# Expert tiles of a conv and mixture-of-experts block: the first layers of both experts on the two 64-row halves of TensorE

### What is the reference?

```python
def _L0_ffn_ref(x, Wg, bg, W1, b1, W2, b2):      # x: tokens of D=64 channels; E=8, H=256
    xf = x.reshape(-1, D)
    gate_logits = xf @ Wg + bg
    top_w, top_i = jax.lax.top_k(gate_logits, 2)
    top_w = jax.nn.softmax(top_w, axis=-1)
    w_dense = jnp.sum(jax.nn.one_hot(top_i, E, dtype=xf.dtype) * top_w[..., None], axis=1)
    out = jnp.zeros_like(xf)
    for e in range(E):
        h = jax.nn.gelu(xf @ W1[e] + b1[e], approximate=False)
        out = out + w_dense[:, e:e + 1] * (h @ W2[e] + b2[e])
    return out.reshape(B, L, D)
...
x = x + _L0_conv_ref(_ln_c(x), ...)
t = _to_tokens(x)
t = t + _L0_ffn_ref(_ln_t(t), ...)
x = _from_tokens(t, x)
```

### What does the change do?

- The turning reads the loaded token rows directly: for each block of 128 tokens, two full fp32 matmuls with the tokens as weights (128 x 64) and the identity as moving operand write the same 64 channels to both column halves, PSUM partitions 0-63 and 64-127. The rounding on ScalarE and the subtraction in SBUF on VectorE go.
- VectorE rounds the turned tile from PSUM to `tok_hi` and takes the rest from PSUM to `tok_lo` (two operations of 128 x 384, where there was one of that size and one of 128 x 192).
- The first layers take three fp32r products (high x high, high x low weights, low x high weights) for each expert and each half of the hidden size, of 64 rows each: the lower expert on rows 0-63, the upper one on rows 64-127, issued alternately to two PSUM banks. There are 12 matmuls a tile with 64 rows of weights, where there were 8 with 128 rows.
- The packs are cut in two DRAM tensors: first layers without the doubled rows (64 x 512 words, 128 KiB an expert) and second layers with the biases (128 x 131 words, 65.5 KiB an expert). A tile has four weight DMAs instead of two.
- TensorE turns tile t+1 before it turns tile t-2 back.

```diff
-PACK = 643
-PACK_LO, PACK_W2, PACK_B1, PACK_B2 = HID, 2 * HID, 2 * HID + 2 * C, 2 * HID + 2 * C + 2
+FIRST = 2 * HID
+SECOND = 2 * C + 3
+SECOND_B1, SECOND_B2 = 2 * C, 2 * C + 2
 GATE_COLS = C + E
...
             sp.wait_ge(w_lo, 2)
-            parts = packs.rearrange("e p n -> p e n")
-            for at, part in ((0, w1_hi[:, :].bitcast(F32).rearrange("p (e n) -> p e n", e=E)),
-                             (PACK_LO, w1_lo[:, :].bitcast(F32).rearrange("p (e n) -> p e n", e=E)),
-                             (PACK_W2, w2_s[:, :, :].rearrange("p (e b) d -> p e (b d)", e=E)),
-                             (PACK_B1, b1_s[:, :].rearrange("p (e b) -> p e b", e=E)),
-                             (PACK_B2, b2_s[:, :].unsqueeze(2))):
-                sp.dma_start(parts[:, :, at:at + part.shape[2]], part,
+            first_parts = firsts.rearrange("e c n -> c e n")
+            second_parts = seconds.rearrange("e p n -> p e n")
+            for at, src in ((0, w1_hi), (HID, w1_lo)):
+                sp.dma_start(first_parts[:, :, at:at + HID],
+                             src[0:C, :].bitcast(F32).rearrange("p (e n) -> p e n", e=E)).then_inc(packed, 16)
+            for at, src in ((0, w2_s[:, :, :].rearrange("p (e b) d -> p e (b d)", e=E)),
+                            (SECOND_B1, b1_s[:, :].rearrange("p (e b) -> p e b", e=E)),
+                            (SECOND_B2, b2_s[:, :].unsqueeze(2))):
+                sp.dma_start(second_parts[:, :, at:at + src.shape[2]], src,
                              allow_slow_non_contiguous=True).then_inc(packed, 16)
...
+        wfirst = [sb(f"wfirst{i}", [P, FIRST]) for i in range(WT)]
+        wsecond = [sb(f"wsecond{i}", [P, 2, SECOND]) for i in range(WT)]
+        tok_hi = [sb(f"tok_hi{i}", [P, N], F32R) for i in range(2)]
+        tok_lo = [sb(f"tok_lo{i}", [P, N], F32R) for i in range(2)]
         hid = [sb(f"hid{i}", [P, N]) for i in range(8)]
...
                     sp.wait_ge(first_out, t - WT + 1)
                     sp.wait_ge(second_out, t - WT + 1)
                 for i, expert in enumerate((lower, upper)):
-                    sp.dma_start(pack[t % WT][:, i, :], packs[bass.ds(expert, 1), :, :]
+                    sp.dma_start(wfirst[t % WT][C * i:C * (i + 1), :], firsts[bass.ds(expert, 1), :, :]
+                                 .rearrange("u p n -> (u p) n")).then_inc(pack_in[t % WT], 16)
+                    sp.dma_start(wsecond[t % WT][:, i, :], seconds[bass.ds(expert, 1), :, :]
                                  .rearrange("u p n -> (u p) n")).then_inc(pack_in[t % WT], 16)
 
             def load_base(d):
...
 
         @block.scalar
         def _(act):
-            def take_high(t):
-                act.wait_ge(xt_in[t % XT], (t // XT + 1) * 16)
-                if t >= PT:
-                    act.wait_ge(turned, t - PT + 1)
-                nc.scalar.activation(pair[t % PT][:, :, 0, :], xt[t % XT][:, :, 0:C], ACT.Copy).then_inc(high, 1)
-
             def gelu(t, hb):
                 n = t * 4 + hb
                 act.wait_ge(h_done, n + 1)
                 if t >= 2:
                     act.wait_ge(y_done, t - 1)
-                e, blk = hb // BLK, hb % BLK
+                blk, e = hb // 2, hb % 2
                 nc.scalar.activation(hid[n % 8][:, :], h_ps[n % HT][:, 0:N], ACT.Gelu,
-                                     bias=pack[t % WT][:, e, PACK_B1 + blk:PACK_B1 + blk + 1]).then_inc(gelu_done, 1)
+                                     bias=wsecond[t % WT][:, e, SECOND_B1 + blk:SECOND_B1 + blk + 1]
+                                     ).then_inc(gelu_done, 1)
 
             def first(t):
                 act.wait_ge(y_done, t + 1)
                 if t >= 2:
                     act.wait_ge(back, t - 1)
                 nc.scalar.activation(ysb[t % 2][0:C, :], y_ps[t % 2][0:C, 0:N], ACT.Identity,
-                                     bias=pack[t % WT][0:C, 0, PACK_B2:PACK_B2 + 1]).then_inc(first_out, 1)
-
-            for t in range(3):
-                take_high(t)
+                                     bias=wsecond[t % WT][0:C, 0, SECOND_B2:SECOND_B2 + 1]).then_inc(first_out, 1)
+
             for t in range(TILES + 2):
                 if t >= 2:
                     first(t - 2)
                 for hb in range(4):
                     if t < TILES:
                         gelu(t, hb)
-                    if hb == 0 and t + 3 < TILES:
-                        take_high(t + 3)
 
         @block.tensor
         def _(pe):
             def turn(t):
-                pe.wait_ge(low, t + 1)
-                pe.wait_ge(high, t + 1)
+                pe.wait_ge(xt_in[t % XT], (t // XT + 1) * 16)
                 if t >= 1:
-                    pe.wait_ge(tok_done, t)
+                    pe.wait_ge(low, t)
                 for j in range(TILE_BLOCKS):
-                    mm = nc.tensor.transpose(x_ps[:, P * j:P * (j + 1)],
-                                             pair[t % PT][:, j, :, :].rearrange("p a c -> p (a c)").bitcast(F32),
-                                             ident[:, :])
+                    for e in range(2):
+                        mm = nc.tensor.matmul(x_ps[C * e:C * (e + 1), P * j:P * (j + 1)],
+                                              xt[t % XT][:, j, 0:C], ident[:, :], start=True, stop=True)
                 mm.then_inc(turned, 1)
 
-            def hidden(t, hb):
-                n = t * 4 + hb
-                if hb == 0:
-                    pe.wait_ge(tok_done, t + 1)
-                    pe.wait_ge(pack_in[t % WT], (t // WT + 1) * 2 * 16)
-                if n >= HT:
-                    pe.wait_ge(gelu_done, n - HT + 1)
-                e, blk = hb // BLK, hb % BLK
-                for at, last in ((0, False), (PACK_LO, True)):
+            def hidden(t, blk):
+                n = t * 4 + 2 * blk
+                if blk == 0:
+                    pe.wait_ge(high, t + 1)
+                    pe.wait_ge(pack_in[t % WT], (t // WT + 1) * 4 * 16)
+                if n + 1 >= HT:
+                    pe.wait_ge(gelu_done, n + 2 - HT)
+                for lot, (at, tok) in enumerate(((0, tok_hi), (HID, tok_hi), (0, tok_lo))):
+                    if blk == 0 and lot == 2:
+                        pe.wait_ge(low, t + 1)
                     cols = slice(at + P * blk, at + P * (blk + 1))
-                    mm = nc.tensor.matmul(h_ps[n % HT][:, 0:N], pack[t % WT][:, e, cols].bitcast(F32R),
-                                          tok[t % 2][:, :], start=not last, stop=last)
-                mm.then_inc(h_done, 1)
+                    for e in range(2):
+                        rows = slice(C * e, C * (e + 1))
+                        mm = nc.tensor.matmul(h_ps[(n + e) % HT][:, 0:N], wfirst[t % WT][rows, cols].bitcast(F32R),
+                                              tok[t % 2][rows, :], start=lot == 0, stop=lot == 2)
+                        if lot == 2:
+                            mm.then_inc(h_done, 1)
 
             def outputs(t):
                 pe.wait_ge(gelu_done, t * 4 + 4)
...
                     pe.wait_ge(second_out, t - 1)
                 for blk in range(BLK):
                     for e in range(2):
-                        at = PACK_W2 + C * blk
-                        mm = nc.tensor.matmul(y_ps[t % 2][C * e:C * (e + 1), 0:N], pack[t % WT][:, e, at:at + C],
-                                              hid[(t * 4 + BLK * e + blk) % 8][:, :],
+                        at = C * blk
+                        mm = nc.tensor.matmul(y_ps[t % 2][C * e:C * (e + 1), 0:N], wsecond[t % WT][:, e, at:at + C],
+                                              hid[(t * 4 + 2 * blk + e) % 8][:, :],
                                               start=blk == 0, stop=blk == BLK - 1)
                 mm.then_inc(y_done, 1)
...
             turn(0)
             for t in range(TILES + 2):
                 if t < TILES:
-                    for hb in range(4):
-                        hidden(t, hb)
+                    for blk in range(BLK):
+                        hidden(t, blk)
+                if t + 1 < TILES:
+                    turn(t + 1)
                 if 0 <= t - 2 < TILES:
                     turn_back(t - 2)
-                if t + 1 < TILES:
-                    turn(t + 1)
                 if 0 <= t - 1 < TILES:
                     outputs(t - 1)
 
         @block.vector
         def _(dve):
-            def take_low(t):
-                dve.wait_ge(high, t + 1)
-                nc.vector.tensor_tensor(pair[t % PT][:, :, 1, :], xt[t % XT][:, :, 0:C],
-                                        pair[t % PT][:, :, 0, :].bitcast(F32), ALU.subtract).then_inc(low, 1)
-
-            def take_turned(t):
+            def take(t):
                 dve.wait_ge(turned, t + 1)
                 if t >= 2:
                     dve.wait_ge(h_done, (t - 1) * 4)
-                nc.vector.tensor_copy(tok[t % 2][:, :], x_ps[:, 0:N]).then_inc(tok_done, 1)
```

(44 more changed lines are left out.)

### What did one profiled run look like?

How to read it: one execution, slowest core, us unless ns; L and a number is a source line. 1 busy time by engine, 2 the same in 40 slices (tenths; PEclk the granted TensorE clock), 3 DMA queues, 4 the chain that set the end, 5 groups by cost and what they waited for, 6 DMA issues and landing times. The chain is left out here.

```text
span 2376.2 us, 34530 instructions
## 1 busy us (share of the span) xinstructions
PE 1942.4 (82%) x10208; PEld 1200.4 (51%) x10208; DVE 1504.7 (63%) x2687; ACT 840.5 (35%) x1540; POOL 937.1 (39%) x977
## 2 busy tenths in 40 slices
PE   4992988998899989999899994307899889899955
PEld 2761444444555545555455554305666666566644
DVE  2541665665878878888778786534566655666634
ACT  2441111111213212222232223205666666666720
POOL 6000000000225341343504437763777777777750
PEclk7995999998989999999999995557999999999976
DMA  7768777777787777777777743227888888888749
GB/s 231 158 134 189 177 199 179 179 191 182 194 202 202 198 204 204 203 201 195 202 199 213 194 115 109 62 87 206 253 249 249 252 250 247 245 247 250 236 136 360
DMA packets 291482, 474.19 MB, mean 200 GB/s; under 512 B 120156, under 2 KB 196059, under 8 KB 268327
## 3 DMA queue, kind: packets, MB, share of 16 engines
q1 hardware_dynamic: 254023, 426.85, 66.2%
q0 software_dynamic: 28832, 30.65, 4.6%
q10 hardware_dynamic: 8448, 14.58, 1.8%
HBM read 392.67 MB, written 81.93 MB: 200 GB/s over the span
## 5 line engine op out<-in xcount | busy, mean ns | idle before, releaser
L954 POOL DMA_INDIRECT token_rows<-gate_rows,gate_index x392 | 411.4, 1049 | 977.8 <-DVE gate_index L1273 864.2
L1153 DVE TENSOR_TENSOR prod<-z_ps,r_all 119x896 f32<-119x896 f32 x512 | 544.5, 1083 | 177.2 <-PE z_ps L1066 150.3
L1485 POOL DMA_INDIRECT mixed<-exp_mix,exp_xt x474 | 485.3, 1024 | 215.3 <-issue 139.0
L1070 PE MATMUL z_ps<-xq,band 112*119 112x448 f32 x1024 | 440.3, 567 | 43.1 <-DVE prod L1153 42.9
L1508 ACT ACTIVATE exp_hid<-exp_h_ps,exp_pack 128x384 f32<-128x384 f32 x632 | 332.0, 580 | 27.4 <-PE exp_h_ps L1552 26.0
L1552 PE MATMUL exp_h_ps<-exp_tok,exp_pack 128*128 128x384 f32 x1264 | 272.1, 358 | 67.7 <-issue 62.3
L1070 PEld LDWEIGHTS z_ps<-xq,band 112*119 112x119 f32 x1024 | 185.5, 190 | 249.5 <-issue 179.0
L1552 PEld LDWEIGHTS exp_h_ps<-exp_tok,exp_pack 128*128 128x128 f32 x1264 | 220.7, 193 | 163.8 <-issue 157.9
L986 ACT ACTIVATE ob<-o_ps 128x448 f32<-128x448 f32 x64 | 34.9, 545 | 619.1 <-PE o_ps L1083 619.1
L1564 PE MATMUL exp_y_ps<-exp_hid,exp_pack 128*64 128x384 f32 x1264 | 242.6, 505 | 0.0
L1083 PE MATMUL o_ps<-prod,pick 119*32 119x448 f32 x2048 | 238.7, 559 | 1.0 <-DVE prod L1153 0.3
(11 more groups left out here) (194 smaller groups left out, 2111.2 us busy)
## 6 DMA issues: line engine op xcount, KB each, us to landing
xq<-xs SPq DMA_DIRECT2D x192, 896.0 KB
exp_pack<-packs SPq DMA_DIRECT2D x316, 321.5 KB
exp_xt<-token_rows SPq DMA_DIRECT2D x158, 120.0 KB
xs<-xpad SPq DMA_DIRECT2D x32, 448.0 KB, 5.7
xin<-in_x_dram SPq DMA_DIRECT2D x8, 1568.0 KB, 10.9
co<-ob SPq DMA_DIRECT2D x512, 24.5 KB
merge_yt<-mixed ACTq DMA_DIRECT2D x28, 448.0 KB, 6.1
mixed<-exp_mix,exp_xt POOLq DMA_INDIRECT x474
```

The costliest lines, as they stand in the source:

```text
L954: pool.indirect_dma_start(out=token_rows[:, :], out_offset=bass.IndirectOffsetOnAxis(ap=index[b % RR][:, j:j + 1], axis=0), in_=rows[b % R ...
L1070: mm = nc.tensor.matmul(zt, band[t % BR][rows_in, at:at + MF], maps, start=True, stop=True)
L1153: nc.vector.tensor_tensor(prod[(NU * t + u) % PR][:, :, :].rearrange("p m (d x) -> p m d x", d=D), z_ps[(NU * t + u) % 3][0:MF, :, 0:CN].r ...
L1485: pool.indirect_dma_start(out=mixed[:, :], out_offset=bass.IndirectOffsetOnAxis(ap=xt[t % XT][:, j, ROW_ID:ROW_ID + 1].bitcast(U32), axis= ...
```

### How fast was the old version?

| | before |
| --- | --- |
| median of 3 runs | 2377.07 us (2375.82 to 2383.13) |
| the profiled execution's own time | 2377.95 us |
| its span | 2376.2 us |
| busy: TensorE matmul / weight load | 1942.4 (82%) / 1200.4 (51%) |
| busy: VectorE / ScalarE / GpSimd | 1504.7 (63%) / 840.5 (35%) / 937.1 (39%) |
| DMA, mean over the span | 200 GB/s, 474.19 MB |
| first layers of the expert stage, first to last start | 1616.6 to 2279.4 us |

### What happened to the run time?

The kernel now needs 9.9% more time.

The changed kernel takes 2612.40 us (2606.95 to 2620.00) against 2376.44 us (2366.01 to 2389.12) before: a ratio of 1.099, 95% interval 1.096 to 1.102. It is 236 us slower. The profiled execution took 2610.3 us, with a span of 2608.5 us.

The account below looks back on a forecast made before the run. The prediction took TensorE's tile time plus memory stalls to bound the expert stage. About 3.8 us a tile makes 600 us, plus 17 for fill and leftover stalls 617, 50 less than now: 2327 us, range 2285 to 2410.

Parts of the forecast that it names:

- most stalls: Expert stage: loading about 42 MB of 165 less was to remove most of the 84 us of stalls.
- 84 us of TensorE's stalls: Expert stage: 667 us less 583 of unstalled TensorE tiles, read as the memory falling behind now and then.
- the overlap of the row halves: First layers on TensorE: twelve matmuls in six concurrent pairs take 1.13 us a tile instead of 1.50, a gain of 0.37.
- the strongest way to a slower kernel: First layers: row halves don't overlap, 2.1 us instead of 1.13, tile 4.75, kernel about 2460 us; slower overall had chance 0.20.
- 17 us of fill: Expert stage: 17 us added to the 600 us of tiles for the fill and leftover stalls, giving 617.
- TensorE's sum: TensorE's time a tile in the expert stage: nearly even, from 3.69 us to about 3.8, 600 us for all tiles.
- the forecast gain: Whole kernel: the expert stage was to take 617 us, 50 less than now, giving 2327 us; chance of faster 0.74.

### Why was the prediction wrong?

The prediction was 2327 us, with 2285 to 2410 as its range; the kernel took 2612.4.

**The main cause.** The change turned two weight DMAs a tile into four, and SyncE, which issues all loads of the expert stage, has no time for them. In a tile without base loads the two pack loads took it 0.85 us and the four new loads 2.39: each 0.44 to 0.48 for the issue, and some 0.2 of register work and gaps between them. The 1.54 us more make 243 over 158 tiles, and the stage grew by 241, from 662.8 to 904.1 us. SyncE has no waits in the changed stage. With the 160 base and conv loads, about 103 us of issuing, moved to ScalarE, the stage fell by 104 us. Cutting the old kernel's pack loads in halves and changing nothing else raised the kernel's time by 10.2%, from 2387.7 to 2626.6 us; the whole change raised it by 9.9%.

**What failed: the price of the DMAs.** The prediction counted bytes only: 2 x 128 of 763 KiB a tile saved, so most stalls should go. It gave the two added DMAs no term in its sum, and they cost 1.54 us a tile. The bytes did go (432 MB against 474 over the run), and the DMA engines stood half idle. Nor did the saved bytes show a gain between two kernels with the same new engine work, in which SyncE needed nearly the same for a tile without base loads (3.40 and 3.30 us): the one with the small packs, every tile loading the same two experts, took 2403.5 us, the one with the old packs 2396.9. The rows needed were in the trace before: a timeline of SyncE shows 3.30 us a tile of its own work, the base loads add 103 / 158 = 0.65, and 3.95 of 4.2 us were taken already. That left 0.25 us a tile for two more DMAs; at the 0.43 us of an old pack load they would have needed 0.85 already.

**What failed before it: what bounded the old kernel.** The prediction read 84 us of TensorE's stalls as the memory falling behind, from DMA engines 83% busy and from ScalarE's 63.9 us of waits for token rows. A wait for a DMA says nothing of why the DMA is late. SyncE's program took 158 x 3.30 + 103 + 19 of waits = 643 of 663 us; most of the rest are pack loads whose issue took longer than usual, up to 1.50 us. With the expert numbers taken out of it alone (every tile loading the same two experts) the old kernel gained 0.9%, and then the next limit stood there: GpSimd with three scatters at 1.28 us a tile. The memory's rate was not what bound the old stage: in that run the same bytes moved in a stage 29 us shorter, and one stretch of it ran at 268 GB/s. That packs of changing experts could come as fast is not shown by it.

**What held: the overlap of the row halves.** The prediction named a loss of this overlap as the strongest way to a slower kernel, at 2460 us (its own 4.75 us a tile and 17 us of fill make 767 for the stage, so 2477). It did not come about: twelve matmuls took 1.24 to 1.26 us against the 1.13 predicted, and 1.50 for eight before. The Trainium skill, TensorEngine Tiling (Array Packing), section "Tiling Modes", says that different tiles of the array can load weights and multiply in parallel. The trace agrees: matmuls of the same 384 columns took 0.10 us each (1.24 / 12), where those of 128 rows took 0.19 (1.50 / 8).

**What held but for its size: TensorE's sum.** Predicted were about 3.8 us a tile, measured 3.99 (turning 0.81 for 0.75, turning back 0.48 for 0.37, first layers 1.26 for 1.13). So TensorE lost 0.3 us a tile, where the prediction had it lose 0.1. With the old weight loads under the new engine work the kernel took 2396.9 us against 2387.7: 0.5% slower even without the added issues. So the forecast gain didn't show without the added issues either. The gain of 0.24 us in the first layers was more than spent on the turning, which went from 0.37 to 0.81 us.

**What is not settled.** A version with the small packs, true experts and SyncE's time freed entirely wasn't tried. With fixed experts, which frees 1.4 us of SyncE's time a tile, it took 2403.5 us, 0.6% over the kernel before, so the runs give no hint that it would win. Why some issues take up to 1.5 us is open too.

### What carries over to other kernels?

Add up the queue that issues the loads as you do for a compute engine: every DMA, register load and address costs it time, and halving a DMA's bytes did not make its issue shorter here. If it shows no waits over a whole stage, and the compute engines start a fixed short time after its last issue, it sets the pace, although no busy share names it. Before cutting a transfer to save bytes, see how much of a step the issuing queue has free; and when TensorE waits for a load, ask whether the load was slow or was issued late.

### What did the runs show of the hardware?

- A DMA of half the partitions took longer to issue: rows of 2572 bytes with a register address took SyncE 333 ns for 128 partitions and 469 ns for each half of 64, in the median. The number of partitions is not all that counts: 128 partitions of 524 bytes took 441 ns, and 64-partition loads of up to 3.5 KiB a partition, with a fixed address, 597 ns.
- One expert number costs SyncE about 0.6 us: a TENSOR_LOAD of 268 ns, 152 ns of register arithmetic, a bounds assertion of 18 ns, and gaps. With the two of the packs left out, the gap between SyncE's load of token rows and its first pack load fell from 1.36 to 0.10 us. The Trainium skill, DMA: Bandwidth & Descriptors, section "Latency and other measured facts", puts the floor of such a load at about 600 ns. The load itself took 268 ns here, less than that; only the step from one expert number to the next comes to 0.6 us.
- The Trainium skill, DMA: Bandwidth & Descriptors, section "Issuing engines are not separate DMA queues", says that issuing from several engines saves only the sequencer's time, usually small beside the DMA. Here that time set the pace of the stage, and moving 160 loads to ScalarE saved 97 us of the kernel's median (2612.4 to 2515.6).
